# A recommendation tower on one core: dense matmuls in fp32 on two row groups, and 128 table rows fetched by SP's queue

### What does this kernel compute?

```python
e = jnp.stack([tbl_0[ids[:, 0]], ..., tbl_15[ids[:, 15]]], axis=1)   # 2048 x 16 x 16
z = einsum('bnh,bnd,nk,khd,kd->bkh', repeat(r_x0, 16), repeat(e, 39), alpha, w, hv)
h = jnp.concatenate([z.reshape(2048, -1), dense_ctx], axis=1)         # 256 + 16 features
h = jnp.maximum(h @ W_top1 + b_top1, 0.0)                              # 512
h = jnp.maximum(h @ W_top2 + b_top2, 0.0)                              # 256
y = h @ W_top3
```

### Which lines change?

Three things. The dense share of the first layer becomes one fp32 matmul for each 128 outputs: features and weights lie twice in SBUF, at partitions 0 and 32, and the two halves of the outputs use one row group each; the splitting into parts and its way through DRAM go. The 128 rows of table 14 for samples 1664 to 1791 leave POOL: SP loads each index into a register and issues a DMA for one row, 23 at the end of each of five steps and 13 at the end of the sixth. All dense matmuls of a unit come after its last contraction, and the order of the last unit's work is another.

```diff
+DENSE_AT = (0, 2 * D)
+FETCHED, FETCH_AT = (13, 14), [23, 23, 23, 23, 23, 13]
...
+        dense = sb("dense", [DENSE_AT[-1] + D, B + N1 // 2])
...
+            def load_dense():
+                for g, at in enumerate(DENSE_AT):
+                    sp.dma_start(dense[at:at + D, 0:B], T["dense_and_weights"][0:D, 0:B]).then_inc(dense_in, 16)
+                    cols = B + N1 // 2 * g
+                    sp.dma_start(dense[at:at + D, B:], T["dense_and_weights"][0:D, cols:cols + N1 // 2]).then_inc(dense_in, 16)
+            def fetch(first, rows):
+                g, t = FETCHED
+                n = GATHERED.index(t)
+                for p in range(first, first + rows):
+                    row = nc.values_load(ids[p:p + 1, g, t:t + 1], engines=(mybir.EngineType.SP,), min_val=0, max_val=VOCAB[t] - 1,
+                                         skip_runtime_bounds_check_because="the DMA checks its own bounds")
+                    sp.dma_start(e_nat[p:p + 1, g, n * D:(n + 1) * D], T[f"tbl_{t}"][bass.ds(row, 1), :]).then_inc(fetched, 16)
...
             for s in range(2, STEPS):
                 sp.wait_ge(x_t_out[s % 2], 16 * X_GROUPS * (s // 2 + 1))
                 for c in range(3):
                     sp.wait_ge(prod_ready, NPIECE * LAST_UNIT_OF[s - 2] + min(2 * (c + 1), NPIECE))
                     load_x(c, s)
                 if s + 2 < STEPS:
                     store_x_t(s + 2)
                     if s + 4 < STEPS:
                         load_x_nat(s + 4)
+                if s == 2:
+                    sp.wait_ge(ids_in[1], 16)
+                fetch(sum(FETCH_AT[:s - 2]), FETCH_AT[s - 2])
...
-            cast_dense(0)
-            cast_dense(1)
-            dense_less(0)
-            dense_less(1)
...
                 for mm in range(2):
-                    part, w_at = slice(mm * W, mm * W + wd), B + (2 * g + mm) * P
-                    nc.tensor.matmul(dst[:, part], dense_parts[:, w_at:w_at + P], dense_parts[:, b], start=mm == 0, stop=False)
-                    nc.tensor.matmul(dst[:, part], dense_parts[LOW_2, N1 + w_at:N1 + w_at + P], dense_parts[LOW_2, b], start=False, stop=False)
+                    for g, row in enumerate(DENSE_AT):
+                        rows, w_at = slice(row, row + D), B + mm * P
+                        nc.tensor.matmul(dst[g][:, mm * W:mm * W + wd], dense[rows, w_at:w_at + P], dense[rows, b], start=mm == 0, stop=False)
...
                 contract(2, u)
-                dense_layer(0, u)
                 contract(3, u)
                 contract(4, u)
-                dense_layer(1, u)
+                dense_layer(u)
...
             transpose_last(1)
+            contract(0, LAST)
+            spread_e(LAST, 1)
+            transpose_last(2)
+            contract(1, LAST)
+            spread_e(LAST, 2)
             second_layer(LAST - 1)
-            spread_e(LAST, 1)
-            contract(0, LAST)
-            contract(1, LAST)
-            transpose_last(2)
             contract(2, LAST)
-            spread_e(LAST, 2)
-            dense_layer(0, LAST)
             contract(3, LAST)
             third_layer(LAST - 1)
             contract(4, LAST)
-            dense_layer(1, LAST)
+            dense_layer(LAST)
```

More of the change, by code:

```diff
@@ L97 @@
 FIRST_E_AFTER = NCH - 4
+FETCHED, FETCH_AT = (13, 14), [23, 23, 23, 23, 23, 13]
+assert sum(FETCH_AT) == P
 WHOLE = 4
@@ L117, in uses_of @@
     if u == LAST:
-        return [("e0", u), ("e1", u), ("b", u - 1), ("e2", u), ("a0", u), ("y", u - 1), ("a1", u)]
+        return [("e0", u), ("e1", u), ("e2", u)] + layers + [("a0", u), ("a1", u)]
     return layers
@@ L132, in emptied_in @@
     if u == LAST:
-        return [("e0", u), a0, a1, ("e1", u), b, ("e2", u), y]
+        return [("e0", u), a0, ("e1", u), a1, ("e2", u), b, y]
     return [a0, a1, b, y]
@@ L153, in interaction_tower @@
         small = sb("small", [P, NA + NCH, D])
-        small_rest = sb("small_rest", [P, NA + NCH, D])
         small_parts = sb("small_parts", [P, NA + NCH, 4, D], BF16)
@@ L170, in interaction_tower @@
         sel_o2 = sb("sel_o2", [P, NOT01, 2, P], BF16)
-        dense_parts = sb("dense_parts", [P, DW], BF16)
+        dense = sb("dense", [DENSE_AT[-1] + D, B + N1 // 2])
         ids = sb("ids", [P, STEPS * SUB, NT], I32)
@@ L196, in interaction_tower @@
         al = prod[:, sel_a_f:sel_a_f + al_f].rearrange("p (k d r) -> p k d r", k=NPIECE, d=DD)
[L197 to L200, removed]
+        rest_f = (NPR - 1) * HALF_H * W
+        small_rest = prod[:, rest_f:rest_f + (NA + NCH) * D].rearrange("p (a d) -> p a d", d=D)
         idx2 = [x[:].bitcast(F16).rearrange("p (t b) -> p t b", b=B) for x in (x0_odd, x1_odd, x2_odd)]
@@ L227, in interaction_tower @@
         gathered_last = [sem(f"gathered_last{c}") for c in range(3)]
-        dense_in, dense_cast, dense_left, dense_low = sem("dense_in"), sem("dense_cast"), sem("dense_left"), sem("dense_low")
-        dense_out, dense_ready = sem("dense_out"), sem("dense_ready")
+        fetched = sem("fetched")
+        dense_in = sem("dense_in")
         small_hi, small_left, small_mid, small_lo = (sem(n) for n in ("small_hi", "small_left", "small_mid", "small_lo"))
@@ L249, in interaction_tower @@
         idx_dram = nc.dram_tensor("idx16", [NDENSE, B], F16, kind="Internal").ap()
-        dense_dram = nc.dram_tensor("dense_by_part", [DROWS, 3, DB], BF16, kind="Internal").ap()
         x_dram = nc.dram_tensor("x_by_f", [STEPS, XT * P, W], F32, kind="Internal").ap()
@@ L277, in load_x @@
                 sp.dma_start(xp[c][s % 2][:], src.to_broadcast([rows, times, HALF_H * W])).then_inc(x_in[c][s % 2], 16)
[L279 to L286, removed]
+            def load_dense():
[10 more added lines that the diff above has]
+                    sp.dma_start(e_nat[p:p + 1, g, n * D:(n + 1) * D], T[f"tbl_{t}"][bass.ds(row, 1), :]).then_inc(fetched, 16)
             sp.dma_start(ids[:, 0:SUB], ids_rows[:, 0:SUB]).then_inc(ids_in[0], 16)
             sp.dma_start(small[:], T["alpha_and_tables"]).then_inc(small_in, 16)
-            for a in range(DENSE_BLOCKS + WEIGHT_BLOCKS):
-                sp.dma_start(dense[D * a:D * a + D], T["dense_and_weights"][0:D, DB * a:DB * a + DB]).then_inc(dense_in, 16)
             sp.dma_start(const[:], T["const"]).then_inc(const_in, 16)
@@ L303, in _ @@
             load_x_nat(1)
-            sp.wait_ge(dense_low, 1)
-            sp.dma_start(dense_dram, dense_part).then_inc(dense_out, 16)
             store_x_t(0)
             load_x_nat(2)
-            load_dense_parts()
+            load_dense()
             sp.wait_ge(x_t_out[0], 16 * X_GROUPS)
@@ L353, in _ @@
                     for t in GATHERED:
-                        gather(SUB * s + at // P + j, t, gathered[u])
+                        if (SUB * s + at // P + j, t) != FETCHED:
+                            gather(SUB * s + at // P + j, t, gathered[u])
             for c, tables in enumerate(LAST_GATHERS):
@@ L369, in _ @@
                 act.dma_start(idx[n], idx_dram[n:n + 1, :].to_broadcast([P, B])).then_inc(idx_all[n], 16)
[L370 to L375, removed]
-            cast_dense(0)
             act.wait_ge(small_left, 1)
-            nc.scalar.activation(small_parts[:, :, 1, :], small_rest[:], ACT.Copy).then_inc(small_mid, 1)
-            cast_dense(1)
+            nc.scalar.activation(small_parts[:, :, 1, :], small_rest, ACT.Copy).then_inc(small_mid, 1)
             def keep(n, g):
@@ L479, in transpose_x @@
                     nc.vector.transpose(x_t[u][:, 16:, :, j], x_nat[u][:, j, 4 * P:].rearrange("p (r a) -> p a r", a=2)).then_inc(x_turned[u], 1)
[L481 to L487, removed]
             dve.wait_ge(idx_in, 16)
@@ L492, in _ @@
             dve.wait_ge(small_hi, 1)
-            nc.vector.tensor_tensor(small_rest[:], small[:], small_parts[:, :, 0, :], ALU.subtract).then_inc(small_left, 1)
-            dense_less(0)
+            nc.vector.tensor_tensor(small_rest, small[:], small_parts[:, :, 0, :], ALU.subtract).then_inc(small_left, 1)
             dve.wait_ge(small_mid, 1)
-            nc.vector.tensor_tensor(small_parts[:, :, 2, :], small_rest[:], small_parts[:, :, 1, :], ALU.subtract).then_inc(small_lo, 1)
-            dense_less(1)
+            nc.vector.tensor_tensor(small_parts[:, :, 2, :], small_rest, small_parts[:, :, 1, :], ALU.subtract).then_inc(small_lo, 1)
             def diagonal():
@@ L532, in _ @@
                             dve.wait_ge(contracted, n - NPR + 1)
-                        if n == NPR - 1:
-                            dve.wait_ge(dense_out, 16)
                         e = e_rep[c][:, l * W:l * W + wd].rearrange("p (o n) -> p o n", o=1).to_broadcast([P, HALF_H, wd])
@@ L588, in transpose_e @@
                 s, at, wd = UNITS[u]
-                pe.wait_ge(gathered[u], 16 * len(GATHERED) * (wd // P))
+                if FETCHED[0] in range(SUB * s + at // P, SUB * s + (at + wd) // P):
+                    pe.wait_ge(gathered[u], 16 * (len(GATHERED) * (wd // P) - 1))
```

(15 more changed lines are left out.)

### What did one profiled run look like?

The page is one execution under the profiler, slowest core; times in us unless marked ns, Lnnn a source line. Parts: engine busy times, 40 slices in busy tenths (PEclk is TensorE's granted clock), DMA queues, the critical chain, the costliest instruction groups (busy, mean ns, idle before and its releaser), DMA issues. The chain is left out here.

```text
span 223.9 us, 4934 instructions
## 1 busy us (share of the span) xinstructions
PE 199.3 (89%) x2081; PEld 144.0 (64%) x2081; DVE 146.4 (65%) x159; ACT 54.8 (24%) x155; POOL 155.0 (69%) x164
## 2 busy tenths in 40 slices
PE   0078989999769999899879899999999999999995
PEld 0045555685423874685457478698988879797874
DVE  3679999968499189359609928564729283655640
ACT  3400080241300411312141032132231313232322
POOL 3877777777777777777777777777777777776000
PEclk9999999999985999999999999999999999999999
DMA  5859994799996999989999759979903950000000
GB/s 138 240 160 340 377 303 122 254 305 228 313 371 136 203 220 400 216 200 387 243 268 404 151 119 335 218 153 360 214 13 123 357 110 8 9 7 9 1 3 0
DMA packets 37534, 44.90 MB, mean 201 GB/s; under 512 B 26989, under 2 KB 30953, under 8 KB 34313
## 3 DMA queue, kind: packets, MB, share of 16 engines
q1 hardware_dynamic: 31856, 42.15, 63.2%
q0 software_dynamic: 5120, 1.32, 5.1%
q10 hardware_dynamic: 536, 1.13, 1.3%
HBM read 39.06 MB, written 5.52 MB: 199 GB/s over the span
## 5 line engine op out<-in xcount | busy, mean ns | idle before, releaser
L344 POOL DMA_INDIRECT e_nat<-in_tbl_dram,ids x160 | 154.8, 968 | 51.2 <-issue 48.5
L537 DVE TENSOR_TENSOR prod<-x_odd,bank 128x1024 f32<-128x1024 f32 (+1 forms) x30 | 45.3, 1570 | 31.4 <-issue 31.2
L537 DVE TENSOR_TENSOR prod<-x_even,bank 128x1024 f32<-128x1024 f32 (+1 forms) x30 | 45.2, 1570 | 28.7 <-issue 24.3
L641 PE MATMUL bank<-prod,c_all 128*32 128x128 f32 (+1 forms) x960 | 48.9, 325 | 5.3 <-DVE prod L537 5.2
L564 PE MATMUL bank<-late,small_parts 125*64 125x512 bf16 x216 | 36.2, 407 | 14.5 <-DVE late L515 14.0
L515 DVE TENSOR_SCALAR late<-x_odd,const 125x2048 bf16<-125x2048 f16 x54 | 36.2, 742 | 4.3 <-DMA x_odd<-idx 2.3
L641 PEld LDWEIGHTS bank<-prod,c_all 128*32 128x32 f32 x960 | 26.9, 111 | 18.6 <-DVE prod L537 8.2
L564 PEld LDWEIGHTS bank<-late,small_parts 125*64 125x64 bf16 x216 | 20.2, 115 | 28.8 <-issue 14.4
L668 PE MATMUL bank<-z,late 128*128 128x128 f32 (+1 forms) x192 | 33.1, 316 | 0.0
L680 PE MATMUL bank<-h,late 128*128 128x128 f32 (+1 forms) x192 | 30.5, 312 | 0.0
L668 PEld LDWEIGHTS bank<-z,late 128*128 128x128 f32 x192 | 27.0, 191 | 2.2
(11 more groups left out here) (44 smaller groups left out, 110.9 us busy)
## 6 DMA issues: line engine op xcount, KB each, us to landing
x_even<-x_by_f SPq DMA_DIRECT2D x12, 1024.0 KB, 9.2
x_odd<-x_by_f SPq DMA_DIRECT2D x12, 1024.0 KB, 9.3
x_by_f<-x_t SPq DMA_DIRECT2D x32, 160.0 KB
x_nat<-in_r_x_dram SPq DMA_DIRECT2D x8, 624.0 KB, 5.7
e_nat<-in_tbl_dram,ids POOLq DMA_INDIRECT x160, 2.3
x_odd<-idx SPq DMA_DIRECT2D x4, 512.0 KB, 7.1
prod<-in_sel_a_dram SPq DMA_DIRECT2D x1, 1280.0 KB, 11.2
x_odd<-idx ACTq DMA_DIRECT2D x2, 512.0 KB, 6.4
```

Source lines behind the costliest of these rows:

```text
L344: nc.gpsimd.indirect_dma_start(e_nat[:, g, n * D:(n + 1) * D], None, T[f"tbl_{t}"], bass.IndirectOffsetOnAxis(ap=ids[:, g, t:t + 1], axis= ...
L537: nc.vector.tensor_tensor(piece[n % NPR][:, 0:HALF_H * wd].rearrange("p (h n) -> p h n", n=wd), x, e, ALU.mult).then_inc(prod_ready, 1)
L641: ins = nc.tensor.matmul(zp[32 * q:32 * q + 32, half * W:half * W + wd], c_all[:, k, pair, :], piece[n % NPR][:, pair * wd:(pair + 1) * wd ...
```

### How long did it take before?

| | before |
|---|---|
| median of 3 runs | 226.34 us (225.82 to 228.16) |
| the profiled execution: time, span | 225.76 us, 223.9 us |
| busy: PE, DVE, POOL, ACT | 199.3, 146.4, 155.0, 54.8 us |
| gathers on POOL | 160, mean 968 ns, 48.5 us more between them |
| replicated x, one load of 1024 KB | 9.2 to 9.3 us from issue to landing |
| PE waiting for gathers before unit 3 | 1.28 us, until 113.83 us |
| transposes of the unit that holds samples 1664 to 1791 | from 186.20 us |

### What did the forecast say?

From 114 us a loop of DVE and PE was taken to set the pace, POOL's gathers beside it. Nothing for the units, 1.1 and 0.9 us at the ends: 226.3 - 2.0 = 224.3 us, range 222.3 to 240.

### What happened to the run time?

The kernel now needs 37.1% more time.

| | before | after |
|---|---|---|
| median | 225.72 us of 6 runs (224.87 to 228.16) | 310.09 us of 6 runs (307.97 to 311.03) |
| ratio | | 1.371, 95% interval 1.366 to 1.377 |
| profiled execution: time, span | 225.76, 223.9 us | 307.97, 306.1 us |
| busy: PE, DVE, POOL | 199.3, 146.4, 155.0 us | 209.4, 145.7, 153.7 us |

What follows compares the result with a forecast made beforehand.

Steps and rivals of the forecast that it cites:

- about 0.45 us a row, which just fits: SP's fetch: issue plus register load of each of 128 rows takes about 0.45 us, all there by 186 us.
- 0.42 us a row: SP ahead of the load of x at 98.52 us: room for 23 rows of 0.42 us each.
- The budget: SP has 63 us free before 186 us; at 0.7 us a row, 128 rows take 90 us, end about 252 us.
- Nothing for the units: Half units: DVE's products bind and the copy of z hides the fp32 matmuls (0.45 to 0.65 us), so no gain.
- The gains at both ends: Both ends of the stretch from 114 us: -1.1 us in the last unit, perhaps -0.9 us early, 2.0 us together.
- 0.9 us early on: Early part: no splitting of the dense part relieves DVE, POOL and SP; unit 3 waits 1.28 us for gathers.

### Why the prediction missed by 86 us

The forecast was a small gain, 224.3 us; the kernel took 310.1 us against 225.7 us.

**The main cause is SP's time for each row.** SP works off one list in order: fetched rows, loads of x, stores of x. From its first register load at 94.5 us to the end of the last row's issue at 266.0 us it worked almost without a wait; of these 171 us the 128 rows took 127 us. A row took 0.99 us, of which 0.49 us is the load of its index into a register. With the fetch alone taken out the kernel took 226.9 us; with the 128 row DMAs kept but constant row numbers in place of the register loads it took 237.7 us, and 228.0 us when these rows were also issued ahead of the last load of x.

**The step that failed: "about 0.45 us a row, which just fits".** It put a plain one-row store at 0.23 us, which was near the 0.27 us that the row's DMA took, and left 0.2 us for a register load for which no row existed. It should have been 0.7 us with the arithmetic and the gaps. Nor did 0.45 us fit by the prediction's own figure of 0.42 us a row ahead of the first load of x; it fitted only the sum over all steps, 63 us for 128 rows. The Trainium skill's page "DMA: Bandwidth & Descriptors", section "Latency and other measured facts", gives a floor of about 600 ns for such a load; here it took 492 ns in the median with a DMA after each and 273 ns when eight stood together, so the traces are below that figure. By the page's figure an estimate would be 0.6 + 0.23 = 0.83 us a row, far above the 0.49 us (63 / 128) that the slack allowed.

**The budget was right in kind.** The prediction said that SP has 63 us free until the rows are needed, and priced a row of 0.7 us at 27 us more. With the measured 0.99 us the same sum gives 128 x 0.99 - 63 = 64 us. It also left out a term: the stores of x, four at a time, that follow the loads of x. Issued right behind these loads, four took SP 10.77 to 11.70 us; in the kernel before, issued 9 to 14 us behind them, they took 2.10 to 3.19 us:

```profile
110.27 3.19 SPq L272 DMA_DIRECT2D x_by_f<-x_t  x4
...
130.30 2.10 SPq L272 DMA_DIRECT2D x_by_f<-x_t  x4
...
143.29 3.06 SPq L272 DMA_DIRECT2D x_by_f<-x_t  x4
```

Three such groups took 33.4 us after and 8.4 us before, +25 us. 64 + 25 = 89 us is 5 us more than the 84 us measured, so the slack of 63 us is a rough figure. With 40 rows fetched by SP and the other 88 gathered by POOL the stores took 9.96 to 12.13 us, but 8 + 2 + 10 us still fitted into a step of about 20 us, and the kernel took 228.0 us.

**What arrives late, and where it shows.** Products waited 75.1 us for x, and PE once 22.8 us for the rows. Part of these waits replaces waits that were there before; the shift of the units splits into 55 us by x and 30 us by the rows. The clock has 1.5 us in it: PE waited so long that its granted clock was 0.50 when the rows arrived, and the way from them to the first product took 3.8 us in place of 2.3 us.

**Nothing for the units: held.** It was said that the dense matmuls ahead of the last contraction stand where DVE binds, and that four fp32 matmuls on two row groups would hide behind the copy of z. Without the fetch the half unit takes 10.19 us as before, the last contraction's wait for DVE grew from 0.16 to 0.75 us, and the four matmuls take 0.64 us, within the 0.45 to 0.65 us forecast and below the 0.87 us that was put for four in a row. That the two row groups make them shorter is argued: no run put them on one.

**The gains at both ends: missed.** Forecast were 1.1 us in the last unit, where DVE's wait for its second e should go, and 0.9 us early on. The profile without the fetch shows what came of them. The last unit's 1.11 us wait of DVE fell to 0.56 us, but from the unit's first product to the last layer it took 13.09 us in place of 13.23 us (208.02 to 221.11, and 208.24 to 221.47). In the chain that ended last PE then works from 209.39 to 220.3 us without a gap, so PE and no longer DVE sets the pace there, and 0.14 us came of the 1.1 us. Of the 0.9 us early on nothing was left in that profile: the fourth unit's products began at 117.71 us, before at 117.59 us. The other five profiles with the same early part tell more. In them the second unit's products began at 76.7 to 77.5 us and the third's at 95.4 to 96.3 us, 1.3 to 2.1 us ahead of the 97.56 us before. Without the fetch the second unit's began only at 80.19 us: the granted clock was 0.77 from 66 to 72 us and 0.75 from 72 to 80 us, so in part at the lower level, after a stretch in which PE waited for DVE ahead of each contraction. In the kernel with constant row numbers the clock was 1.00 from 72 to 80 us. Half of the first unit's first layer, in the one profile and in the other:

```profile
73.29 3.34 PE L633 MATMUL bank<-z,late 128*128 128x256 f32 x8
...
71.55 1.99 PE L649 MATMUL bank<-z,late 128*128 128x256 f32 x8
```

So the early gain exists in those five, and in the profile without the fetch it was lost where the low clock fell on PE's own work. How often it is lost so, the profiles don't show; the median without the fetch was not below the one before.

### What carries over to other kernels?

Before an engine that issues DMAs gets work per row, write down its list in order, with the time for each entry and the time by which the entry behind it must be out: here the slack was about 63 us and the rows took 127 us. Price a DMA whose address comes from a register with its register load (0.99 us a row here, 0.32 us without the load); loads in groups of eight took 0.77 us a row. Put small DMAs ahead of the big loads, not behind them: the same rows behind 3 MB came 14 us after their issue and held PE for 9.6 us.

### What did the runs show of the hardware that was not expected?

A register load on SP takes 0.49 us with a DMA after each, and 0.27 us when eight stand together. What the difference consists of, no run here shows.

A row DMA behind large loads on the same queue is held up: 14 us from issue to use with constant row numbers and the last 13 rows behind 3 MB of x, about 1.2 us in the changed kernel, where no load was in flight. The Trainium skill's page "DMA: Bandwidth & Descriptors", section "Queues, rings and completion order", says that on each DMA engine descriptors are consumed in ring order. The run with the rows ahead of the last load fits it: the wait of 9.6 us was gone and the kernel took 228.0 us in place of 237.7 us. That the load's own traffic slowed the rows, whatever their order, is not ruled out by it.

The issue itself is held up too. In the changed kernel four stores right behind three loads of 1 MB took SP 10.97 us; in the kernel before, four stores 14 us behind such loads took 2.10 us. Why, no run here shows.
